# Tree stage: the rests of the rounded nodes move from GpSimd to VectorE, and TensorE's order changes

**Trace summary.** One profiled execution on the slowest core, in us unless ns is written; L12 is line 12 of the kernel. 1 busy time (PEld: TensorE's weight loads), 2 busy tenths in 40 slices (PEclk: granted clock), 3 DMA queues, 4 the chain that ended last, 5 costly groups with the idle time before them and its releaser, 6 DMA issues.

```text
span 1007.8 us, 20130 instructions
## 1 busy us (share of the span) xinstructions
PE 844.3 (84%) x7412; PEld 701.0 (70%) x7412; DVE 766.0 (76%) x1774; ACT 590.2 (59%) x1475; POOL 144.2 (14%) x218
## 2 busy tenths in 40 slices
PE   7899998777886349999998177999999987588997
PEld 5688885454565239999998134777777766468786
DVE  4789886895595728888885757788888869699994
ACT  4688883743554226777773135888888865134423
POOL 0000001040040420000004400111111100034324
PEclk9999999977998559999999775999999977899998
DMA  7353210302300145666633203011111030000000
GB/s 256 127 205 110 97 44 5 123 2 101 131 3 11 42 156 200 220 214 240 239 141 106 73 0 126 22 43 44 42 26 42 22 126 1 0 1 1 1 17 26
DMA packets 33815, 85.26 MB, mean 85 GB/s; under 512 B 5817, under 2 KB 15553, under 8 KB 29249
## 3 DMA queue, kind: packets, MB, share of 16 engines
q1 hardware_dynamic: 28112, 75.99, 21.2%
q0 software_dynamic: 1536, 4.20, 1.3%
q10 hardware_dynamic: 4080, 3.93, 1.1%
HBM read 62.61 MB, written 19.40 MB: 81 GB/s over the span
## 4 chain that ended last, share of the span: by engine, by line
PE 56%; DVE 26%; ACT 9%; issue 4%; POOL 3%; DMA 2%; SPq 0%; ACTq 0%; DVEq 0%; POOLq 0%
PE ps L606 20%; PE ps L966 8%; PE ps L636 7%; PE ps L642 5%; PE ps L585 4%; ACT e L1250 3%; DVE big_b L2129 3%; PE ps L650 3%; DVE big_b L2130 2%; DVE mx L1701 2%; DVE big_b L2120 2%; DVE big_b L2134 2%; POOL moe_in L2181 2%; PE ps L796 2%; DVE self_max L1773 1%
## 5 line engine op out<-in xcount | busy, mean ns | idle before, releaser
L1250 ACT ACTIVATE e<-ps,mx 128x256 f32<-128x256 f32 x256 | 119.5, 482 | 38.0 <-DVE mx L1701 37.9
L636 PE MATMUL ps<-kts,QM 32*128 32x256 f32 x768 | 94.8, 416 | 10.2 <-ACT e L1250 5.1
L1701 DVE TENSOR_REDUCE mx<-ps 128x4 f32<-128x1024 f32 x64 | 78.3, 1224 | 27.1 <-PE ps L636 26.3
L636 PEld LDWEIGHTS ps<-kts,QM 32*128 32x128 f32 x768 | 57.3, 191 | 30.5 <-issue 18.5
L1989 DVE TENSOR_TENSOR w_lo<-big_a,w_hi 128x1024 fp32r<-128x1024 f32 x60 | 73.0, 1223 | 4.0 <-ACT w_hi L1396 3.9
L1427 ACT ACTIVATE gact<-ps,bb1s 128x256 f32<-128x256 f32 x120 | 50.4, 471 | 39.4 <-PE ps L606 22.5
L1396 ACT ACTIVATE w_hi<-big_a 128x1024 fp32r<-128x1024 f32 x60 | 63.2, 1060 | 16.0 <-PE ps L966 15.7
L606 PE MATMUL ps<-xb_hi,w_hi 128*128 128x256 f32 x240 | 69.5, 289 | 3.0 <-DVE xb_lo L1972 1.6
L606 PE MATMUL ps<-xb_lo,w_hi 128*128 128x256 f32 x240 | 68.0, 283 | 0.0
L606 PE MATMUL ps<-xb_hi,w_lo 128*128 128x256 f32 x240 | 68.0, 283 | 0.0
L966 PE MATMUL ps<-w_hi,h_hi 128*128 128x256 f32 x240 | 67.2, 280 | 0.3 <-DVE h_lo L1982 0.3
(11 more groups left out here) (243 smaller groups left out, 2550.0 us busy)
## 6 DMA issues: line engine op xcount, KB each, us to landing
big_a<-in_we SPq DMA_DIRECT2D x30, 1024.0 KB, 6.5
ctxs<-in_ctxT SPq DMA_DIRECT2D x16, 256.0 KB, 3.5
ctx_parts<-ctx_hi SPq DMA_DIRECT2D x16, 256.0 KB, 2.0
ctx_parts<-ctx_lo SPq DMA_DIRECT2D x16, 256.0 KB, 2.5
ctx_hi<-ctx_parts SPq DMA_DIRECT2D x16, 256.0 KB, 2.7
ctx_lo<-ctx_parts SPq DMA_DIRECT2D x16, 256.0 KB, 3.0
moe_in<-big_b SPq DMA_DIRECT2D x5, 768.0 KB, 4.7
xs<-moe_in SPq DMA_DIRECT2D x15, 256.0 KB, 5.2
```

Source lines behind the costliest of these rows:

```text
L636: return pe.matmul(ps[:, bank, half * SK:(half + 1) * SK], QM[32 * r:32 * r + 32, mp, g, b * 2 * S:(b + 1) * 2 * S], kts[32 * r:32 * r + 3 ...
L1250: i = act.activation((e1, e2)[mp][:, u % 4, r * SK:(r + 1) * SK], ps[:, r, mp * SK:(mp + 1) * SK], ACT.Exp, bias=mx[:, u % 4, n:n + 1], ac ...
L1701: dve.tensor_reduce(mx[:, u % 4, 4 * hp:4 * hp + 4], ps[:, 2 * hp:2 * hp + 2, :].rearrange("p r (m n) -> p (r m) n", m=2), X_AXIS, ALU.max ...
```

**Starting point.**

| what | us |
|---|---|
| median of three runs | 1012.97 (1010.83 to 1013.58) |
| the profiled execution | 1009.64, of which the trace's span is 1007.8 |
| VectorE busy from 900 to 990 | 86.5 of 90 |
| TensorE busy from 930 to 960 | 27.64 of 30, at granted clock 1.00 |
| TensorE's granted clock, 860 to 870, 880 to 890, 990 to 1000 | 0.84, 0.72, 0.74 |
| tile 0, VectorE, start of the comparison to end of the masking | 882.51 to 890.47 |
| one 128x1024 subtraction on VectorE in the expert stage (`w_lo`) | 1.22 |
| one 128x512 step of the walk on VectorE | 0.70 |
| one add of the logits' biases, 128x1020 / of a tile's output | 1.21 / 0.42 |
| 48 output matmuls of tile 1, and of tile 7 | 910.72 to 916.49, and 7.47 from 997.79 |
| first group of tile 7's transposes | 993.79 |

**Task.**

```python
x = oldx.reshape(-1, DIM)                       # 1024 x 256
logits = x @ W_in.T + b_in                      # 1024 x 2040
decisions = (logits > 0)                        # per node: go right?
acts = silu(logits)
for d in range(DEPTH):                          # walk: dmap marks the nodes on the path
    moves = take(decisions, current)
    current = (current - cur_platform) * 2 + moves + next_platform
    dmap = dmap + one_hot(current, N_NODES)
out = (acts * dmap) @ W_out.T                   # 1024 x 256
return x + out
```

**Change tried.** GpSimd's subtractions go to VectorE (`nodes_rest`). TensorE's order becomes transposes of tile i, logits of tile i+2, outputs of tile i; the logits wait for each half of the banks apart. VectorE adds the biases of tile i+1 right after masking tile i, then adds the output of tile i-1, makes the rests of tile i, and walks tile i+1. The rests of the output weights are made half ahead of tile 0's biases and half after tile 0's node rests. The logits of tiles 0 and 1, the walk of tile 0 and the last two pairs of tokens are interleaved.

```diff
@@ -1043,8 +1043,9 @@
             def tree_logits(i):
 
                 pe.wait_ge(s_xlast, i // 2 + 1)
-                wge(pe, s_lread, 2 * i)
                 for q in range(4):
+                    if q % 2 == 0:
+                        wge(pe, s_lread, 2 * i + q // 2 - 1)
                     for c in range(C):
                         m = three_passes(ps[:, q, 0:QUARTER], (x_hi, x_lo), (slice(None), c, slice(i * P, (i + 1) * P)),
                                          (wi_hi[q], wi_lo[q]), (slice(None), c, slice(None)), c == 0, c == C - 1)
@@ -1053,8 +1054,6 @@
 
             def tree_rest(i):
 
-                if i + 1 < TILES:
-                    tree_logits(i + 1)
                 for q in range(4):
                     pe.wait_ge(s_path, 2 * i + q // 2 + 1)
                     wge(pe, s_th, i * 4 + q - 1)
@@ -1062,6 +1061,8 @@
                         n = q * 4 + j
                         m = pe.transpose(ps[:, 4 + q % 2, j * P:(j + 1) * P], acts[:, n * P:(n + 1) * P], ident)
                     m.then_inc(s_tt, 1)
+                if i + 2 < TILES:
+                    tree_logits(i + 2)
                 wge(pe, s_tx, i)
                 for n in range(NB):
                     if n % 4 == 0:
@@ -1077,6 +1078,7 @@
             pe.wait_ge(s_tree_lo, 4)
             tree_logits(0)
             transpose_last(2)
+            tree_logits(1)
             transpose_last(3)
             pe.wait_ge(s_xlast, 4)
             for i in range(TILES):
@@ -1519,11 +1521,12 @@
             round_last(1)
             deviation(3)
             round_last(2)
-            round_last(3)
 
             def trees(i):
                 act.wait_ge(s_lread, 2 * i + 2)
                 act.activation(nodes, logit, ACT.Silu).then_inc(s_silu, 1)
+                if i == 0:
+                    round_last(3)
                 for q in range(4):
                     act.wait_ge(s_tt, i * 4 + q + 1)
                     if q == 0:
@@ -2099,8 +2102,6 @@
                 dve.tensor_tensor(dst, src, hi.bitcast(F32), ALU.subtract).then_inc(s_xlast, 1)
 
             layer_norms((X, XN, add_bank(X), None, s_xn), after={1: lambda: split_last(0), 2: lambda: split_last(1)})
-            split_last(2)
-            split_last(3)
             link(dve.memset(acts[:, WIDTH:], 0.0))
             dve.wait_ge(s_tree_b, 16)
 
@@ -2110,16 +2111,25 @@
             link(dve.tensor_copy(tree3(path)[:, :, 0:1], k("ones").unsqueeze(1).broadcast_to([P, TREES, 1])))
             inner = 2 ** DEPTH - 1
 
-            def trees(i):
+            def output_rest(n):
+
+                cols = slice(n * NB * D // 4, (n + 1) * NB * D // 4)
+                dve.tensor_tensor(wo_lo[:, cols], wout[:, cols], wo_hi[:, cols].bitcast(F32), ALU.subtract).then_inc(s_tree_lo, 1)
+
+            def add_biases(i):
+
                 for part in range(2):
                     dve.wait_ge(s_logit, 2 * i + part + 1)
                     if part == 0:
                         wge(dve, s_silu, i)
-                        wge(dve, s_path, 2 * i)
                     cols = slice(part * 2 * QUARTER, (part + 1) * 2 * QUARTER)
                     dve.tensor_tensor(logit[:, cols].rearrange("p (q n) -> p q n", q=2), ps[:, 2 * part:2 * part + 2, 0:QUARTER],
                                       bin_b[:, cols].rearrange("p (q n) -> p q n", q=2), ALU.add).then_inc(s_lread, 1)
+
+            def walk(i):
+
                 dve.wait_ge(s_lread, 2 * i + 2)
+                wge(dve, s_path, 2 * i)
                 link(dve.tensor_scalar(tree3(dec)[:, :, 0:inner], tree3(logit)[:, :, 0:inner], 0.0, None, ALU.is_gt))
                 for d in range(DEPTH):
                     n0, n1, w = 2 ** d - 1, 2 ** (d + 1) - 1, 2 ** d
@@ -2128,24 +2138,46 @@
                     left, right = kids[:, :, 0:2 * w:2], kids[:, :, 1:2 * w:2]
                     link(dve.tensor_tensor(right, par, de, ALU.mult))
                     link(dve.tensor_tensor(left, par, right, ALU.subtract))
+
+            def mask_nodes(i):
+
                 dve.wait_ge(s_silu, i + 1)
                 for part in range(2):
                     cols = slice(part * 8 * P, min((part + 1) * 8 * P, WIDTH))
                     dve.tensor_tensor(nodes[:, cols], nodes[:, cols], path[:, cols], ALU.mult).then_inc(s_path, 1)
-                if i == 0:
-                    dve.wait_ge(s_tree_hi, 5)
-                    for n in range(4):
-                        cols = slice(n * NB * D // 4, (n + 1) * NB * D // 4)
-                        dve.tensor_tensor(wo_lo[:, cols], wout[:, cols], wo_hi[:, cols].bitcast(F32), ALU.subtract).then_inc(s_tree_lo, 1)
-                else:
-                    add_trees(i - 1)
+
+            def nodes_rest(i):
+
+                for q in range(4):
+                    dve.wait_ge(s_th, i * 4 + q + 1)
+                    blocks = slice(4 * q, 4 * q + 4)
+                    dve.tensor_tensor(mt_lo[:, blocks, :], mt[:, blocks, :], mt_hi[:, blocks, :].bitcast(F32), ALU.subtract).then_inc(s_tc, 1)
 
             def add_trees(i):
 
                 dve.wait_ge(s_ty, i + 1)
                 dve.tensor_tensor(X[:, i, :], ps[:, 6, 0:D], X[:, i, :], ALU.add).then_inc(s_tx, 1)
+
+            dve.wait_ge(s_tree_hi, 5)
+            output_rest(0)
+            output_rest(1)
+            add_biases(0)
+            split_last(2)
+            walk(0)
+            split_last(3)
+            mask_nodes(0)
             for i in range(TILES):
-                trees(i)
+                if i + 1 < TILES:
+                    add_biases(i + 1)
+                if i:
+                    add_trees(i - 1)
+                nodes_rest(i)
+                if i == 0:
+                    output_rest(2)
+                    output_rest(3)
+                if i + 1 < TILES:
+                    walk(i + 1)
+                    mask_nodes(i + 1)
             add_trees(TILES - 1)
 
 
@@ -2199,17 +2231,6 @@
                 pool.wait_ge(s["factor_ready"], 2 * j + 1)
                 pool.wait_ge(s["sums_ready"], j + 1)
                 pool.tensor_tensor(cc[:, 1, n:n + 2], cc[:, 0, n:n + 2], inv[:, :, 1], ALU.mult).then_inc(s["factor_ready"], 1)
-
-            def split_nodes(i):
-                for q in range(4):
-                    pool.wait_ge(s_th, i * 4 + q + 1)
-                    if q == 0:
-                        wge(pool, s_ty, i)
-                    blocks = slice(4 * q, 4 * q + 4)
-                    pool.tensor_tensor(mt_lo[:, blocks, :], mt[:, blocks, :], mt_hi[:, blocks, :].bitcast(F32), ALU.subtract).then_inc(s_tc, 1)
-
-            for i in range(TILES):
-                split_nodes(i)
 
 
 def _kmaj(w):
```

**Forecast.** VectorE looked like the bound, but elastic, with TensorE setting the period just as much. Gains of 2.5 + 2.5 + 1 + 0.7 = 6.7 us, perhaps one more, gave 1006.0 us, range 1002.0 to 1010.0.

**Effect.** The kernel now needs 1.0% less time.

The changed kernel takes 1000.47 us (median of four runs, 998.04 to 1001.21) against 1011.9 (1009.31 to 1013.58): a ratio of 0.9897, 95% interval 0.9854 to 0.9939. The profiled execution took 1000.28 us, of which the span is 998.5; before, 1009.64 and 1007.8. So the traces hold 9.3 us of the difference, within the interval; the medians differ by 11.4.

A forecast was written before the change was run, and what follows sets the result against it.

The forecast's parts named there:

- Steady tiles set by TensorE: Steady tiles: TensorE sets the period as much as VectorE; four us of interference removed gains about 0.2 us a tile, 1 in all.
- Tile 0 to tile 1: Tile 0: two output rests move into VectorE's wait, two cost 1.22 us each, node rests join the path; 2.5 us net.
- Tile 7: Last tile, whose masking waits on VectorE alone: gains perhaps 0.7 us.
- The start: Ahead of tile 0's walk: it starts near 878 instead of 882.5, two us are given back, some 2.5 us remain.
- a wait for the last token pair: After tile 0's walk start: waiting for that pair behind the logits of tile 1 gives back two us.
- The end: Last outputs: less idling of TensorE ahead of them may add one us, outside the 6.7 us sum.

**Why the prediction was wrong on the size.**

**The cause.** The kernel is faster because tile 0 no longer holds up the tree stage. From its first logits to the transposes of tile 1 it took 38.87 us and takes 32.15: 6.72 of the 9.3 us that the traces differ by. With the old start of the stage and everything else changed, the kernel took 1012.09 us, no gain; with the new start alone, 1004.57, and from tile 0's first logits to tile 7's transposes it had 5.03 of the 8.33 us that the whole change gains there. The largest single part is the place of the output weights' rests: put back in a row behind tile 0's masking, they alone made the kernel 1006.03 us and cost 4.50 us up to tile 7. The new place of the token pairs and of tile 1's logits, put back alone, cost 1.68 us (1003.51 us for the kernel) in a trace whose logits of tile 0 took 5.56 us, where the changed kernel's took 7.14; with 7.14 in both it would be about 3.3, an estimate (1.68 + 1.58). TensorE's old order put back alone cost 1.75 (1002.14 us), nearly all of it in tile 0, and the node rests put back on GpSimd 0.65 us (1002.28 us), about what the stretch to tile 7 lost. These are differences of single traces. The biases that VectorE adds right after masking, and the logits' wait for each half of the banks apart, stand in every run, and what they do alone is not shown.

**Steady tiles set by TensorE: right.** The prediction had VectorE's lost time as elastic and 0.2 us a tile to be gained. The period, from one tile's transposes to the next, fell from 14.70 to 14.51 us, 0.9 us over the five periods from tile 1 to tile 6. VectorE was busy for 86.32 of the 90 us from 900 to 990 before (not 86.5), and yet had slack: with the rests back on GpSimd, a 128x8 step of VectorE took 1.15 us again and the period was still 14.53.

**Tile 0 to tile 1, 2.5 us forecast: 2.35 measured, right in size and only half in mechanism.** The forecast counted VectorE's work alone: less time for the output weights' rests, more for tile 0's node rests. After the change TensorE sets this stretch, with 72 matmuls back to back, and it needs the new order for that: with the old order put back alone the stretch took 17.17 us, a gain of 0.63 instead of 2.35. That the sum left the order out and still came out close is luck.

**Tile 7, 0.7 us forecast: right, 0.68.** The stretch from tile 6's transposes to tile 7's went from 12.86 to 12.18 us; in the changed kernel with the rests back on GpSimd it was 12.88.

**The start, 2.5 us forecast: 4.37 measured.** This is the step that failed: a wait for the last token pair, priced at two us, that did not come. The prediction said that the walk would start near 878 instead of 882.5 (it starts at 878.52, and counted from tile 0's first logits it starts 4.73 us earlier), but that waiting for the last token pair behind the logits of tile 1 would give two us of this back. There was no such wait; the pair cost 0.6 us, its own subtraction. The prediction names no duration for the logits of tile 1. At the 7.03 us that tile 0's had taken, the pair would have been ready some 1.1 us after the walk, which with the subtraction is near the two us; that it reckoned so is not shown. In the changed kernel these logits follow tile 0's and four transposes without a gap, at a granted clock of 1.00 (2.4 GHz), and are over in 5.63 us. ScalarE then rounds the pair by 883.72, and VectorE comes to it from the walk at 884.02 without having idled (TensorE's, ScalarE's and VectorE's timelines):

```profile
876.86 0.47 PE L606 MATMUL ps<-wi_hi,x_hi 128*128 128x510 f32 x1
...
882.49 0.60 PE L1040 MATMUL ps<-con,XN 128*128 128x128 f32 x4
```

```profile
883.12 0.60 ACT L1515 ACTIVATE x_hi<-ps 128x512 fp32r<-128x512 f32 x1 [2.17 <-PE ps L1040]
```

```profile
884.02 0.69 DVE L2102 TENSOR_TENSOR x_lo<-ps,x_hi 128x512 fp32r<-128x512 f32 x1
```

The windows of the changed kernel and of the kernel before (us, busy time of TensorE's matmuls, its weight loads, VectorE, ScalarE and GpSimd, each with its number of instructions, then granted clock, DMA share, GB/s):

```profile
876.00:882.00 6.00, 6.00 (x29) 4.91 (x28) 5.38 (x15) 3.79 (x3) 0.00 (x0) 1.00 0.00 0
```

```profile
876.00:882.00 6.00, 1.00 (x8) 0.55 (x6) 3.45 (x6) 2.48 (x3) 0.00 (x0) 0.73 0.00 1
882.00:886.00 4.00, 3.38 (x9) 2.75 (x10) 3.59 (x13) 1.91 (x1) 0.00 (x0) 0.55 0.00 0
```

Before, TensorE was busy for 1.00 of the 6 us from 876, and the logits of tile 1 that began then, at 882.62, ran at a mean of 0.55 up to 886. The Trainium skill, "TensorE: Matmul & The Clock Gate", section "What's actually happening", has two levels, 1.2 GHz for an idle engine and 2.4 GHz for a busy one; the trace agrees, with 1.00 in the stretch without a gap and a mean of 0.55 behind the idle one.

**The end, left out of the sum as "may add one": 1.71 measured, by chance as far as the runs show.** The prediction's reason was less idling of TensorE ahead of the last outputs. It idled 3.06 us ahead of tile 7's transposes instead of 3.54, but what counted is that tile 7's 48 outputs took 5.67 us instead of 7.47. The chain of waits, before, after, and in the kernel with all but the new start:

```profile
997.79 7.47 PE ps L606 x48
```

```profile
990.23 5.67 PE ps L606 x48
```

```profile
1000.59 7.50 PE ps L606 x48
```

The windows before and after, in tile 7's transposes and outputs:

```profile
995.80:997.80 2.00, 2.00 (x9) 1.74 (x10) 0.00 (x0) 1.71 (x4) 2.00 (x2) 0.50 0.19 66
997.80:999.80 2.00, 2.00 (x11) 2.00 (x11) 0.00 (x0) 1.11 (x3) 2.00 (x3) 0.50 0.04 8
999.80:1001.80 2.00, 2.00 (x12) 2.00 (x12) 0.00 (x0) 0.00 (x0) 0.84 (x1) 0.53 0.00 0
```

```profile
986.20:988.20 2.00, 1.87 (x8) 1.47 (x8) 1.40 (x2) 0.95 (x2) 0.00 (x0) 0.53 0.00 0
988.20:990.20 2.00, 1.72 (x10) 1.49 (x11) 1.39 (x2) 1.71 (x5) 0.00 (x0) 0.61 0.19 66
990.20:992.20 2.00, 2.00 (x20) 2.00 (x19) 1.19 (x2) 1.47 (x4) 0.00 (x0) 1.00 0.04 8
```

Before, the clock at 0.50 (1.2 GHz) lay over the second half of the transposes and the first four us of the outputs. After, it lay over the transposes alone, and there it cost no more than before: they also wait for ScalarE's copies, and took 4.03 us after and 4.00 before (from their start to the first output matmul). No run shows that the change brings this about: with the same code for tile 7 and the same 3.06 us of idling ahead of it, the kernel with all but the new start took 14.10 us from tile 7's transposes to the end, the whole change 12.30, the shortest of the eight traces.

Together the start was 1.9 us and the end 1.7 us too small; of this 0.7 is lost again, since the stage begins 0.74 us later in the trace after. That explains the 9.3 us between the traces against the 6.7 of the sum. The medians, 1011.9 and 1000.47, differ by 2.1 us more, which no trace explains; runs of the kernel before alone lay between 1004.68 and 1016.18. So 1000.47 lies below the low bound of 1002 in part for a reason that stays open.

**What to carry to other kernels.**

At the start of a pipelined stage, ask of each instruction ahead of the first tile's result whether that tile needs it; work for later goes into the first waits. Here two halves of such work, moved out of a row, were worth 4.50 us; taking GpSimd's interference out of all eight tiles was worth 0.65. An engine that looks full because another one holds it up may have slack: look whether its neighbour runs without a gap. And a piece that the trace shows after an idle stretch of TensorE is not to be priced at that duration where the change closes the gap.

**What the runs showed of the hardware.**

- A 128x1024 subtraction on VectorE with both operands in SBUF took 2.03 us (mean of four) beside GpSimd's subtractions and 1.22 (mean of four) without them; the 128x1020 add with one operand in PSUM took 1.21 us in both cases. The Trainium skill, "SBUF — State Buffer", section "SBUF: two separate sides", says that VectorE and GpSimd contend for one port pair, among others where VectorE has two SBUF inputs and GpSimd reads SBUF; these times agree.
- The same 128x512 subtraction took 1.27 to 2.26 us on GpSimd (median 1.29) before the change and 0.68 to 0.70 on VectorE (median 0.69) after it.
- The end of the kernel, from tile 7's transposes on, took 12.30 to 14.10 us over the eight traces. Its 48 output matmuls took 5.67 us where the granted clock was 1.00 from their start on, and 7.47 to 7.50 where the first 3.8 us or more of them ran at 0.50.
